# One-hot comparison with its row numbers in PSUM, one transpose bank, and another split of the picks

**Profiler page.** The page is one execution under the profiler, slowest core; times in us unless marked ns, Lnnn a source line. Parts: engine busy times, 40 slices in busy tenths (PEclk is TensorE's granted clock), DMA queues, the critical chain, the costliest instruction groups (busy, mean ns, idle before and its releaser), DMA issues.

```text
span 418.4 us, 7373 instructions
## 1 busy us (share of the span) xinstructions
PE 370.6 (89%) x2976; PEld 349.6 (84%) x2976; DVE 162.2 (39%) x337; ACT 168.7 (40%) x360; POOL 290.5 (69%) x292
## 2 busy tenths in 40 slices
PE   0768995989989999989999898989989999998797
PEld 0668994979989889989999888989989989896686
DVE  2787670621176024911286024911286026601010
ACT  3352433343524445343524344343524444353312
POOL 6887777777777777777777777777777777772000
PEclk9998998899999999999999999999999999999959
DMA  7897725653273326542574425542573324433210
GB/s 206 257 280 201 102 57 104 137 124 89 74 180 103 97 61 143 137 112 55 84 175 101 92 67 143 135 108 53 77 187 101 93 58 121 115 81 76 40 23 2
DMA packets 62571, 46.55 MB, mean 111 GB/s; under 512 B 41845, under 2 KB 56405, under 8 KB 62538
## 3 DMA queue, kind: packets, MB, share of 16 engines
q1 hardware_dynamic: 51194, 26.88, 28.8%
q0 software_dynamic: 9216, 18.89, 16.5%
q10 hardware_dynamic: 2128, 0.31, 0.5%
HBM read 38.69 MB, written 7.36 MB: 110 GB/s over the span
## 4 chain that ended last, share of the span: by engine, by line
POOL 55%; PE 22%; issue 17%; DMA 4%; ACT 1%; ACTq 1%
POOL rows L372 55%; PE mlp_ps L456 11%; PE gram_ps L400 5%; PE turn_ps L416 4%; DMA rows<-tbl,index 3%; PE unit_ps L385 2%; ACTq L256 1%; ACTq L257 0%; DMA index<-gathered_ids 0%; ACT hidden L527 0%; ACT hidden L531 0%; ACT emb L482 0%; ACT gram L501 0%; ACT emb L515 0%; ACT hidden L534 0%
## 5 line engine op out<-in xcount | busy, mean ns | idle before, releaser
L372 POOL DMA_INDIRECT rows<-tbl,index x288 | 290.3, 1008 | 89.7 <-issue 86.5
L570 DVE TENSOR_SCALAR one_hot<-ids_sb,row_sb 128x512 fp32r<-128x512 int32 x272 | 132.3, 519 | 197.0 <-PE turn_ps L416 187.5
L416 PE MATMUL turn_ps<-one_hot,halves 128*128 128x256 f32 x1088 | 151.0, 292 | 5.7 <-DVE one_hot L570 4.9
L416 PEld LDWEIGHTS turn_ps<-one_hot,halves 128*128 128x128 f32 x1088 | 138.6, 193 | 7.0 <-DVE one_hot L570 5.5
L400 PE MATMUL gram_ps<-emb 128*108 128x108 f32 x1024 | 108.8, 264 | 5.7 <-ACT emb L487 4.4
L400 PEld LDWEIGHTS gram_ps<-emb 128*108 128x108 f32 x1024 | 104.1, 175 | 8.9 <-ACT emb L482 6.9
L501 ACT COPY gram<-gram_ps 108x432 f32<-108x432 f32 x128 | 66.2, 518 | 49.0 <-PE gram_ps L400 44.4
L385 PE MATMUL unit_ps<-eye_sb,rows 128*128 128x128 f32 x288 | 47.1, 283 | 28.4 <-DMA rows<-tbl,index 28.2
L482 ACT COPY emb<-unit_ps 128x512 f32<-128x512 f32 (+1 forms) x80 | 43.6, 546 | 68.1 <-PE unit_ps L385 67.3
L385 PEld LDWEIGHTS unit_ps<-eye_sb,rows 128*128 128x128 f32 x288 | 33.6, 144 | 36.5 <-DMA rows<-tbl,index 22.1
L456 PE MATMUL mlp_ps<-pairs,wp 117*128 117x256 f32 (+1 forms) x324 | 51.0, 304 | 0.0
(11 more groups left out here) (13 smaller groups left out, 28.9 us busy)
## 6 DMA issues: line engine op xcount, KB each, us to landing
ids_sb<-picked_ids SPq DMA_DIRECT2D x32, 256.0 KB, 7.9
gram_scratch<-gram SPq DMA_DIRECT2D x28, 182.2 KB
rows<-tbl,index POOLq DMA_INDIRECT x288
gram<-tbl SPq DMA_DIRECT2D x6, 512.0 KB, 6.8
raw_pairs<-gram_scratch SPq DMA_DIRECT2D x21, 117.0 KB
emb<-tbl SPq DMA_DIRECT2D x2, 640.0 KB, 13.6
gram_scratch<-gram SPq DMA_DIRECT2D x28, 42.2 KB
x_tile<-x_t SPq DMA_DIRECT2D x16, 64.0 KB, 2.7
```

Of the source, the lines that this page charges most:

```text
L372: nc.gpsimd.indirect_dma_start(out=rows[:, n % ROW_SLOTS, a, :], out_offset=None, in_=tables[f], in_offset=bass.IndirectOffsetOnAxis(ap=in ...
L416: last = nc.tensor.matmul(turn_ps[(NT * c + turn) % 2][:, a * CHUNK:(a + 1) * CHUNK], halves[:, half, at:at + DIM], one_hot[:, (PICKS * c ...
L570: nc.vector.tensor_scalar(one_hot[:, i % RING, 0:size], ids_sb[:, slot, 0:size], row_sb[:, kind, part:part + 1], None, ALU.is_equal).then_ ...
```

**Old kernel.**

| | before |
|---|---|
| time, median of 3 runs | 420.01 us (419.36 to 421.36) |
| profiled execution | 420.2 us, span 418.4 us |
| granted TensorE clock, mean | 0.975 of full speed |
| chain that ended last, by engine | POOL 55%, PE 22%, issue 17%, DMA 4% |
| PE waiting for gathered rows | 28.2 us, of which one wait of 10.6 us |

**Task.**

```python
e = jnp.stack([tbl_0[ids[:, 0]], ..., tbl_25[ids[:, 25]]], axis=1)
combined = jnp.concatenate([dense[:, None, :], e], axis=1)
interactions = jnp.einsum('bfd,bgd->bfg', combined, combined)
z = jnp.concatenate([dense, interactions[:, _IU0, _IU1]], axis=1)
h = jnp.concatenate([z, dense], axis=1)
h = jnp.maximum(h @ W_top1 + b_top1, 0.0)   # 607 -> 512
h = jnp.maximum(h @ W_top2 + b_top2, 0.0)   # 512 -> 256
y = h @ W_top3                              # 256 -> 1
```

**Change tried.** The row numbers that the one-hots are compared with are copied once from SBUF into a PSUM bank. The comparison becomes a `tensor_tensor` of the indices (SBUF) and one column of that bank, broadcast, where it was a `tensor_scalar` with a per-partition number from SBUF. The bank comes from the transposes: they have one in place of two, so each unit waits until ScalarE has taken the unit before it. From the third tile on, 12 picks of a chunk in place of 5 stand in the odd slot, and 22 in place of 29 in the even one.

```diff
-ODD_PICKS, SECOND_PICKS = 5, 20
+ODD_PICKS, SECOND_PICKS = 12, 20
...
-        unit_ps = [pb(f"unit_ps{i}") for i in range(2)]
+        unit_ps = pb("unit_ps")
+
+        row_ps = pb("row_ps")[:, 0:len(PART_KINDS) * max(PART_KINDS)]
...
-                if n >= 2:
-                    pe.wait_ge(unit_taken, n - 1)
+                if n >= 1:
+                    pe.wait_ge(unit_taken, n)
                 for a in range(UNIT_SIZES[u]):
-                    last = nc.tensor.transpose(unit_ps[n % 2][:, a * TILE:(a + 1) * TILE],
+                    last = nc.tensor.transpose(unit_ps[:, a * TILE:(a + 1) * TILE],
...
-                kind = PART_KINDS.index(parts)
-                nc.vector.tensor_scalar(one_hot[:, i % RING, 0:size], ids_sb[:, slot, 0:size],
-                                        row_sb[:, kind, part:part + 1], None, ALU.is_equal).then_inc(one_hot_ready, 1)
+                at = PART_KINDS.index(parts) * max(PART_KINDS) + part
+                nc.vector.tensor_tensor(one_hot[:, i % RING, 0:size], ids_sb[:, slot, 0:size],
+                                        row_ps[:, at:at + 1].broadcast_to([P, size]),
+                                        ALU.is_equal).then_inc(one_hot_ready, 1)
...
             dve.wait_ge(row_in, 16)
+            nc.vector.tensor_copy(row_ps, row_sb[:, :]).then_inc(row_placed, 1)
+            dve.wait_ge(row_placed, 1)
```

More of the change, by code:

```diff
@@ L182, in build @@
         halves = sb("halves", [P, 2, ALL_PARTS * DIM], F32R)
-        row_sb = sb("row_sb", [P, len(PART_KINDS), max(PART_KINDS)])
+        row_sb = sb("row_sb", [P, len(PART_KINDS) * max(PART_KINDS)])
         ids_sb = sb("ids_sb", [P, ID_SLOTS, 2 * CHUNK], I32)
@@ L227, in build @@
         high_split, low_split = sem("high_split"), sem("low_split")
-        row_in, eye_in, wp_in, weights_in = sem("row_in"), sem("eye_in"), sem("wp_in"), sem("weights_in")
+        row_in, row_placed, eye_in, wp_in, weights_in = sem("row_in"), sem("row_placed"), sem("eye_in"), sem("wp_in"), sem("weights_in")
         wp_high, wp_split, dense_summed = sem("wp_high"), sem("wp_split"), sem("dense_summed")
@@ L482, in take_unit @@
                 nc.scalar.copy(emb_place(t, PLACE[UNITS[u][0]], size),
-                               unit_ps[n % 2][:, 0:size * TILE].rearrange("d (f q s) -> d f q s", f=size, s=MEMBERS)
+                               unit_ps[:, 0:size * TILE].rearrange("d (f q s) -> d f q s", f=size, s=MEMBERS)
                                ).then_inc(unit_taken, 1)
@@ L534, in take_acc @@
                     nc.scalar.copy(y_row[:, 0:n], src[0:1, 0:n]).then_inc(mlp_taken, 1)
-            act.dma_start(row_sb[:], row_of).then_inc(row_in, 16)
+            act.dma_start(row_sb[:], row_of.rearrange("p k n -> p (k n)")).then_inc(row_in, 16)
             act.dma_start(eye_sb[:, :], eye).then_inc(eye_in, 16)
```

**Predicted.** GpSimd's gather calls were taken as the bound, with TensorE second. 17 us off the calls, less 5 us given back to TensorE and a slower start, made 420 - 12 = 408 us, range 401 to 415.

**After the run.** Change in run time: -2.8%.

The changed kernel took 408.57 us (median of 6 runs, 406.76 to 413.55) against 419.69 us (6 runs, 417.95 to 421.36): a ratio of 0.9718, with a 95% interval of 0.9684 to 0.9752. The profiled execution took 406.76 us with a span of 404.9 us; it is the fastest of the six.

What follows compares the result with a forecast made beforehand.

Steps and rivals of the forecast that it cites:

- GpSimd sets the pace: GpSimd's 288 gather calls, about 380 us back to back, then some 38 us of TensorE's tail.
- its calls fall from 1.15 to 0.94 us under one-hots: Gather calls while VectorE builds one-hots: 1.15 us before, expected at 0.94 us almost throughout.
- one of its operands: One-hot comparison on VectorE: taking one operand out of SBUF stops it holding up calls, 17 us gained.
- 17 us off the chain of calls: GpSimd's gathers: 288 times 0.07 us is 20 us, less about 3 us for table and pair splits staying in SBUF.
- 5 us of that come back through TensorE and a slower start: Of the 17 us gained, 5 us given back to TensorE as second limit and to the slower start.
- a new comparison of 0.65 to 0.73 us: VectorE's two-operand comparison of 512 columns: 0.65 to 0.73 us estimated, against 519 ns for the old one.
- the even slot's run of 20 nearly in balance: Even slot: 4 one-hots built ahead, 16 taking 11 us to build, against 10 us of TensorE's picks and units among them.
- odd slots longer but absorbed: Odd slots get longer with 12 picks moved, but the five row slots absorb that; no size given.
- one transpose bank cheap: TensorE's transposes: a single bank costs little, as units stand microseconds apart; no size given.
- TensorE the second limit: TensorE: busy 370.6 us, with little over 20 us of idle time between 60 us and GpSimd's end.
- The strongest way to the other side: Rival: comparison takes 0.8 us or more, TensorE waits at picks, time 428 us; slower given chance 0.09.
- 25 us of waits: In that rival, TensorE waits about 0.3 us in each of 272 picks beyond what the ring hides, 25 us in all.

Runs made afterwards that it cites:

- pairs of pieces: Changed kernel with both compared operands in SBUF, each 512-column comparison built as two instructions of 384 and 128 columns: 421.57 us, beside 421.38 us for the kernel before.

**Why the prediction came out right, and which of its steps did not.**

The main cause is shown: the new comparison no longer holds up GpSimd's gather calls. They took 290.3 us in all before and 277.1 us after, the last one started 13.1 us earlier, and the profiled span is 13.5 us shorter. With the new split of the picks alone the calls stayed at 291.2 us and the kernel took 419.78 us, a ratio of 0.9992 (0.9966 to 1.0018); with the new comparison and the old split the calls took 277.2 us and the kernel 414.48 us, a ratio of 0.9789 (0.9673 to 0.9905).

- Forecast: GpSimd sets the pace, and its calls fall from 1.15 to 0.94 us under one-hots. Right: in a run of 20 one-hots they stayed at 0.94 to 0.95 us, and the calls over 0.97 us fell from 81 to 19. The Trainium skill's "SBUF — State Buffer", section "Who interferes with whom", says that a VectorE instruction with at most one SBUF input, outside the 2-port modes, does not contend with GpSimd; those calls agree.
- Forecast: the gain is there because "one of its operands" leaves SBUF. Too simple, and the step of the mechanism that failed. With the old form, `tensor_scalar`, and its per-partition number moved to PSUM the calls took 290.0 us and the kernel 420.88 us: no gain. With the new form, `tensor_tensor`, and both operands in SBUF they took 288.3 us and the kernel 417.79 us. Only the new form with one operand in PSUM sets the calls free.
- Forecast: 17 us off the chain of calls (288 times 0.07 us, less 3 us). Measured 13.2 us. The median call before was 944 ns, so what was to be had was 288 times 64 ns, 18.4 us, which I had rounded up to 20; and 5.2 us of it stayed (277.1 less 288 times 944 ns), against the 3 us allowed for the table and pair splits, which still read SBUF twice. The 19 calls over 0.97 us hold 4.8 us of it, and each begins while VectorE copies, casts or splits; the longest, 2.01 us from 30.21 us on, lies under two table splits that begin at 29.91 us and take 2.88 us.
- Forecast: 5 us of that come back through TensorE and a slower start. In the profiled executions nothing did: 13.1 us of earlier gathers became 13.5 us. TensorE's picks did get longer, 157.0 against 151.0 us busy (150.4 us with the old form, the same split and its number in PSUM), but its waits for rows fell from 28.2 to 14.0 us and hid that. The two mis-sized terms, 4 us too much gained and 5 us too much given back, cancelled in the 408 us, and that was luck. The profiled execution after is the fastest of its six; by the medians, 11.1 us apart, some 2 us of the 13.1 us came back.
- Forecast: a new comparison of 0.65 to 0.73 us, 679 ns measured; and the even slot's run of 20 nearly in balance. Right: with 29 picks in the even slot in place of 22, and all else as changed, the last gather still started at 366.4 us but the span was 412.6 against 404.9 us, with TensorE's picks slowed from 0.52 to 0.59 us each as a long run went on. I had not seen how much the split would be worth. Of the 7.7 us between the profiled spans, 2.7 us come from the slower picks; 3.9 us arose earlier, around a wait for a gathered row and a stretch at a granted clock of 0.50 behind it, such as the changed kernel has too, and how much of them the split caused is open. The timed runs are too scattered (410.09 to 420.6 us) to fix it.
- Forecast: odd slots longer but absorbed, one transpose bank cheap, TensorE the second limit. Right: GpSimd waited 2.1 us for TensorE in all, no transpose waited for ScalarE, and 60% of the chain is now TensorE's.

The strongest way to the other side, a time of 428 us, asked for a comparison of 0.8 us or more; it took 0.68 us. Its 25 us of waits do not follow from its own terms: 272 picks times 0.3 us are 82 us, and what the ring of four would hide of them was not worked out.

**What to carry to other kernels.**

Where GpSimd's indirect DMAs set the pace, look at their durations with VectorE busy and idle side by side: the difference, times the number of calls under VectorE's work, is what there is to win. A slower VectorE instruction that leaves GpSimd alone can be the better one, if the work that feeds on it is spread so that the slower pace is not felt; the second part has no worth without the first, and each part is tested on the end of the engine that it is meant for, not on the total alone.

**What the runs showed of the hardware.**

The delay of a gather call follows the rhythm of VectorE's instructions, not its busy share. With both operands in SBUF, comparisons every 0.626 us left calls at 0.94 us behind a first one of 1.34 us, and pairs of pieces every 0.67 us gave calls of 1.03 us, one every 1.34 us, though VectorE was busy without a break in both. The calls start every second comparison in either case. With one operand in PSUM two comparisons of a run take 1.20 us, which the 1.25 us from call to call does not match, and still no call under them was held up; so those calls are free, and not just in step. The old form fits the same picture, but this was only argued: three comparisons of 0.49 us last 1.47 us, and a 1.16 us call with the 0.30 us behind it 1.46 us. The Trainium skill's "SBUF — State Buffer", section "SBUF: two separate sides", calls the shared ports "an exclusive lock, not a bandwidth split", held for a whole instruction; the steps of 1.25 and 1.34 us agree with a wait for the end of an instruction. Which part of the call does the waiting no run here shows.

With the calls free the two engines are nearly level: TensorE takes 44.72 us for a chunk (its products of an even tile start at 127.15, 171.87 and 216.59 us), and the 36 calls of a chunk at 1.25 us take 45.0 us. Later the chain goes back to the gathers for two stretches, up to 261.89 and 307.10 us, and the chunks behind those take 45.30 and 45.10 us. In the chain of waits of the kernel after:

```profile
127.15 4.97 PE gram_ps L402 x48
...
171.87 4.97 PE gram_ps L402 x48
...
216.59 4.97 PE gram_ps L402 x48
...
261.89 0.95 POOL rows L374
...
307.10 0.95 POOL rows L374
```
